# A CIN tower kernel: one of the three wide adds of each quarter chunk goes to an accumulating DMA

## The chip, the cores and the metric

One core of a Trainium2 chip runs the whole kernel. The metric is the device time of one execution in microseconds (us); less is better.

## What is computed

A recommendation tower with a batch of 512 rows. For each row, 64 embeddings of 16 numbers are gathered (`e`, 512x64x16). Three layers of a compressed interaction network (CIN) follow, each with 128 outputs; between them and the output stand three small dense layers. All is float32.

```
e = stack([tbl_f[ids[:, f]] for f in range(64)], axis=1)        # (512, 64, 16)
x_vec = e
for W, b in ((W0, b0), (W1, b1), (W2, b2)):
    z = einsum('bhd,bfd->bhfd', x_vec, e).reshape(B, h * f, d)
    x_vec = einsum('oc,bcd->bod', W, z) + b[None, :, None]
    outs.append(x_vec.sum(axis=2))
h = concatenate(outs + [dense_ctx], axis=1)                     # (512, 400)
h = relu(h @ W_top1 + b_top1)
h = relu(h @ W_top2 + b_top2)
y = h @ W_top3
```

The middle layer is the costly one: for each of the 8192 pairs (b, d) it contracts 128 x 64 products with W1.

## The kernel before

**Tiling.** The batch is cut into 16 chunks of 32 rows, so a chunk has 32 x 16 = 512 columns (b, d). A chunk is cut again into four quarters, called q in the code and here, of 128 columns each. TensorE takes the 128 columns of a q as the stationary side and W1 as the moving one, in 16 units (loop variable `u`, 64 in a chunk) of 4 fields x 128 outputs = 512 columns of PSUM. A unit is three matmuls (L662, L664, L666), since x1 and W1 are split into a high and a low float32r part. The result of a unit, y[column, field, output], must then be multiplied by e[column, field] and summed over the fields.

**Batches of four units.** Four units form a batch `j` (16 in a chunk, four in a q; `b = j % 4` is its number in the q). ScalarE evicts the first three units of a batch from three PSUM banks (`y_act_ps`), 12 activations of 128x128 with the scale e[column, field] (L427), into slot `b` of `batch_sb`, a tile of four slots of 128x1536. VectorE takes the fourth unit from one of two banks (`y_dve_ps`) with four instructions that multiply and add onto the first third of the same slot (L548). The semaphores `y_act` (three a batch) and `y_dve` (one a batch) tell that a slot is full.

**The wide adds.** When batch b = 1, 2 or 3 is done, VectorE makes one add of 128x1536 (L566): slot 0 plus slot 1 into `acc` for b = 1, then `acc` plus slot b. There are two `acc`, by the parity of q. The semaphore `added` counts these, `ADDS` = 3 a q.

**The fold.** GpSimd (POOL) waits for the last add of the q and folds the 1536 columns of `acc` to 128 in five adds (L341 three times, L345, L348), one after the other by the semaphore `folded`, and writes `x2t`. Between folds, GpSimd issues the gathers: 16 indirect DMAs a chunk (L323), four in each q, for the chunk three ahead (`AHEAD`). In program order a q is: four gathers, fold. Chunks 13 to 15 have no gathers to issue.

**Who waits for the slots.** ScalarE may write slot b of a q only when the add that read the slot in the q before is done (L422). TensorE needs a bank of `y_act_ps` that ScalarE has emptied before it writes it again, so the unit of batch j + 1 waits for that of batch j.

**The other work of TensorE.** Between the units stand, at fixed places of u, nine items of layer 0 for the next chunk (L595, `ITEM_AFTER`: u = 1, 6, 11 in the first q, 16, 22, 29 in the second, 37, 44 in the third, 51 in the fourth), two transposes (after u = 29), the products for layer 2 (L622, L628, `G_AFTER`: u = 20, 25, 30, 34) and, in each fourth chunk, 16 groups of eight matmuls of layer 2 (L643, `W2_AFTER`, six of them in the third q and ten in the fourth). VectorE makes the inputs `z` of the items (L504) from `xs`, which SyncE loads from DRAM.

The order on each engine is the order of the code. The loop over chunks is in `run_chunks`; `at(g, c, per_chunk, more)` is the value that a semaphore has after a number of chunks and `more` steps.

```
dve.wait_ge(y_act, at(g, c, 3 * BATCHES, 3 * j + 3))
dve.wait_ge(y_dve, at(g, c, BATCHES, j + 1))
```

Of the kernel before, what the change touches and what calls it, by code (L numbers as in the profile page):

```python
# [35 lines left out]
ALU = mybir.AluOpType  # L36
# [3 lines left out]
P = 128  # L40
# [6 lines left out]
GC = 4  # L47
# [8 lines left out]
NQ = NC // P  # L56
UF = NC // H
BATCHES = NQ * FIELDS // UF // 4
UNITS = 4 * BATCHES
PERQ = BATCHES // NQ  # L60


ADDS = 3
FOLD_WIDTHS = (6, 3, 1)
FOLD_STEPS = len(FOLD_WIDTHS) + 2
AHEAD = 3
# [4 lines left out]
GATHERS = CB // 2  # L71
# [21 lines left out]
def at(g, c, per_chunk, more):  # L93

    return GC * per_chunk * g + (per_chunk * c + more)


def cin_tower(nc, ids, table, dense_t, consts, params, b1_row, w0a, w0b, w1, w2, wt1, wt2, out):
    ctx = ExitStack()
    with ctx:  # L100
        def sb(name, shape, dt=F32):
            return ctx.enter_context(nc.sbuf_tensor(name, shape, dt))
# [4 lines left out]
        def sem(name):  # L107
            return ctx.enter_context(nc.semaphore(name))
# [8 lines left out]
        vmax = const_sb[:, GPQ + P:GPQ + P + 1]  # L117
        voff = const_sb[:, GPQ + P + 1:GPQ + P + 2]
        rows_sb = sb("rows_sb", [P, NCHUNK * GATHERS], I32)
        rows_chunk = sb("rows_chunk", [P, GC, GATHERS], I32)  # L120
        carrier = sb("carrier", [P, 1])
        xg = sb("xg", [P, GC, GATHERS * DIM])
        w0_sb = sb("w0_sb", [P, T0, H])
        w1h = sb("w1h", [P, FIELDS, H], F32R)
# [8 lines left out]
        batch_sb = sb("batch_sb", [P, PERQ, 3, NC])  # L133
# [77 lines left out]
        y_act = sem("y_act")  # L211
        y_dve = sem("y_dve")
        added = sem("added")
        folded = sem("folded")
        x0bd_ready = sem("x0bd_ready")
        s2_done = sem("s2_done")
# [12 lines left out]
        def run_chunks(eng, chunk):  # L229

            chunk(0, 0, 0)
            with eng.Fori(0, NG - 1) as g:
                for c in range(1, GC + 1):
                    chunk(g, c, None)
            for c in range(1, GC):
                chunk(NG - 1, c, GC * (NG - 1) + c)
# [75 lines left out]
        @block.gpsimd  # L312
        def _(pool):
            pool.wait_ge(rows_ready, 1)

            def gather(chunk, copies, s, fold_between=None):
                nc.gpsimd.tensor_copy(rows_chunk[:, s, :], rows_sb[:, bass.ds(GATHERS * chunk, GATHERS)])\
                    .then_inc(rows_copied, 1)
                pool.wait_ge(rows_copied, copies)

                nc.gpsimd.tensor_tensor(carrier[:], vmax, voff, ALU.add)
                for j in range(GATHERS):
                    nc.gpsimd.indirect_dma_start(  # L323
                        out=xg[:, s, j * DIM:(j + 1) * DIM], out_offset=None, in_=table,
                        in_offset=bass.IndirectOffsetOnAxis(ap=rows_chunk[:, s, j:j + 1], axis=0))\
                        .then_inc(gathered[s], 16)
                    if fold_between and j % (GATHERS // NQ) == GATHERS // NQ - 1:
                        fold_between(j // (GATHERS // NQ))

            for c in range(AHEAD):  # L330
                gather(c, c + 1, c)
            pool.wait_ge(b1_loaded, 16)

            def fold(g, c, q):

                par, x2 = q % 2, c % 2
                pool.wait_ge(added, at(g, c, ADDS * NQ, ADDS * (q + 1)))
                for n, width in enumerate(FOLD_WIDTHS):
                    if n > 0:
                        pool.wait_ge(folded, at(g, c, FOLD_STEPS * NQ, FOLD_STEPS * q + n))  # L340
                    nc.gpsimd.tensor_tensor(acc[:, par, 0:width, :], acc[:, par, 0:width, :],  # L341
                                            acc[:, par, width:2 * width, :], ALU.add).then_inc(folded, 1)
                n = len(FOLD_WIDTHS)
                pool.wait_ge(folded, at(g, c, FOLD_STEPS * NQ, FOLD_STEPS * q + n))
                nc.gpsimd.tensor_tensor(acc[:, par, 0, :], acc[:, par, 0, :], acc[:, par, 2, :], ALU.add)\  # L345
                    .then_inc(folded, 1)
                pool.wait_ge(folded, at(g, c, FOLD_STEPS * NQ, FOLD_STEPS * q + n + 1))
                nc.gpsimd.tensor_tensor(x2t[:, x2, q, :], acc[:, par, 0, :], b1_sb[:], ALU.add)\  # L348
                    .then_inc(folded, 1)

            def chunk(g, c, k):
                if not (k is not None and k + AHEAD >= NCHUNK):
                    s = (c + AHEAD) % GC
                    if k != 0:
                        pool.wait_ge(x0t_done, at(g, c, 1, 0))
                        pool.wait_ge(x0_stored[s], 32 * g + 32 * ((c + AHEAD) // GC))
                    gather(GC * g + c + AHEAD, GC * g + c + AHEAD + 1, s, lambda q: fold(g, c, q))
                else:
                    for q in range(NQ):
                        fold(g, c, q)  # L360

            run_chunks(pool, chunk)

        @block.scalar
        def _(act):
# [50 lines left out]
            def chunk(g, c, k):  # L416
                par = c % 2
                act.wait_ge(x0t_ready, at(g, c, 1, 1))
                for j in range(BATCHES):
                    q, b = j // PERQ, j % PERQ  # L420
                    if q > 0 or k != 0:
                        act.wait_ge(added, at(g, c, ADDS * NQ, ADDS * (q - 1) + max(b, 1)))  # L422
                    for i in range(3):
                        act.wait_ge(y_done, at(g, c, UNITS, 4 * j + i + 1))
                        for n in range(UF):
                            f = UF * (4 * b + i) + n
                            last = nc.scalar.activation(batch_sb[:, b, i, n * H:(n + 1) * H],  # L427
                                                        y_act_ps[i][:, n * H:(n + 1) * H], ACT.Copy,
                                                        scale=scale_of(par, q, f))
                        last.then_inc(y_act, 1)  # L430
                        for p in range(W2P - W2RING):
                            if c == GC and (W2_AFTER[p] + 1, W2_AFTER[p] + 2)[W2_AFTER[p] % 4 == 2] == 4 * j + i:
                                act.wait_ge(w2_used, W2P * g + p + 1)
                                load_w2(p + W2RING)
                    if k != 0 and j in COPY_G_AFTER:
                        if COPY_G_AFTER[j] == 0:
                            copy_s2(g, c)
                        copy_g(g, c, COPY_G_AFTER[j])
                    if k != NCHUNK - 1 and j == COPY_X0T_AFTER:
                        if k != 0:  # L440
                            act.wait_ge(x0bd_ready, at(g, c, NQ, 0))
                        copy_x0t(1 - par, at(g, c, 1, 2))
                    if k != NCHUNK - 1 and j == X1_AFTER:
                        make_x1(g, c)
                    if (c == GC or k == NCHUNK - 1) and j == 0:
                        for p in range(W2RING):
                            load_w2(p)
                    if c == GC and j == X3_AFTER:
                        copy_x3(g)

            run_chunks(act, chunk)

            act.wait_ge(added, ADDS * NQ * NCHUNK)
            for i in range(1, W2P // W2RING):
                n = W2RING * W2F
# [19 lines left out]
        def _(dve):  # L475
# [61 lines left out]
            def chunk(g, c, k):  # L537
                par = c % 2
                dve.wait_ge(x0t_ready, at(g, c, 1, 1))
                for j in range(BATCHES):  # L540
                    q, b = j // PERQ, j % PERQ
# [3 lines left out]
                    for n in range(UF):  # L545
# [3 lines left out]
                            out=slot, in0=y_dve_ps[j % 2][:, n * H:(n + 1) * H], scalar=scale_of(par, q, f),  # L549
                            in1=slot, op0=ALU.mult, op1=ALU.add)  # L550
                    last.then_inc(y_dve, 1)
                    if j in MAKE_ITEM_AFTER:
                        r = MAKE_ITEM_AFTER[j]
                        ahead = 1 if r < ZRING else 0
                        if not (k is not None and k + 1 + ahead >= NCHUNK):
                            make_item(g, c + ahead, r, False)
                    if b > 0:
                        dve.wait_ge(y_act, at(g, c, 3 * BATCHES, 3 * j + 3))
                        dve.wait_ge(y_dve, at(g, c, BATCHES, j + 1))
                        if b == 1:  # L560
                            if k != 0 or q > 1:
                                dve.wait_ge(folded, at(g, c, FOLD_STEPS * NQ, FOLD_STEPS * (q - 1)))
                        else:
                            dve.wait_ge(added, at(g, c, ADDS * NQ, ADDS * q + b - 1))
                        summed = acc[:, q % 2, :, :].rearrange("p (s f) o -> p s (f o)", f=UF)
                        nc.vector.tensor_tensor(summed, batch_sb[:, 0, :, :] if b == 1 else summed,  # L566
                                                batch_sb[:, b, :, :], ALU.add).then_inc(added, 1)
                    if k != 0:
                        for e in MAKE_BD_AFTER.get(j, ()):
                            make_bd(g, c, e)  # L570
# [206 lines left out]
```

## Time and profile before

| | |
|---|---|
| time, median of 3 runs | 1173.95 us (1172.79 to 1173.95) |
| the profiled execution: its time | 1182.47 us |
| the profiled execution: its span, first to last instruction | 1180.6 us |
| mean granted TensorE clock | 0.990 |
| TensorE busy | 1127.4 us (95%) |
| TensorE weight loads busy | 784.8 us (66%) |
| ScalarE busy | 909.9 us (77%) |
| VectorE busy | 859.2 us (73%) |
| GpSimd busy | 677.3 us (57%) |
| DMA queues of SyncE, ScalarE, GpSimd | 28.4%, 5.0%, 1.8% of the 16 DMA engines |

The profile is of one execution. A group of rows is headed by the line of the kernel; `busy` is the time in which the engine had that work, `mean ns` that of one instruction. A wait is put down to what ended it. Chain shares tell how much of the span each engine held when one follows the last instruction back from releaser to releaser: TensorE has 88% of it, ScalarE 6%.

### The profile page before, as it was taken

What the parts mean: (1) busy time and instruction counts of PE and PEld (TensorE: products, weight loads), DVE (VectorE), ACT (ScalarE), POOL (GpSimd) and SP (SyncE); (2) the same over time, 40 slices, a digit from 0 to 9 for tenths busy, and PEclk for the clock granted to TensorE, in tenths of its full rate; (3) what the DMA queues carried; (4) which work ended last, traced back from release to release, by engine and by line L of the source; (5) the groups of instructions that cost most, each with busy time, mean ns of one, the idle gap of its engine ahead of it and who ended that gap; (6) DMA issues with size and microseconds to landing.
All of it is one profiled execution on the core that took longest, in us unless ns stands there. A gap on an engine that the chain in (4) does not pass through costs nothing.

```text
span 1180.6 us, 18115 instructions
## 1 busy us (share of the span) xinstructions
PE 1127.4 (95%) x4468; PEld 784.8 (66%) x4468; DVE 859.2 (73%) x1468; ACT 909.9 (77%) x3205; POOL 677.3 (57%) x612
## 2 busy tenths in 40 slices
PE   0699999999999899999999999999999999999999
PEld 0267666666768667667767777667676876766646
DVE  4368878787885578888786567888787568878740
ACT  3068888888986589798987579888888578889941
POOL 7776858676765347768584444858676431323330
PEclk9999999999999899999999999999999999999989
DMA  6863333233436233333344533233343623311020
GB/s 229 180 144 96 74 79 91 70 78 85 110 79 147 59 93 74 79 75 92 77 109 98 129 75 77 65 85 77 79 109 78 164 67 76 76 52 50 1 107 1
DMA packets 63679, 105.76 MB, mean 90 GB/s; under 512 B 10673, under 2 KB 19761, under 8 KB 62674
## 3 DMA queue, kind: packets, MB, share of 16 engines
q1 hardware_dynamic: 47170, 85.55, 28.4%
q10 hardware_dynamic: 8208, 16.86, 5.0%
q0 software_dynamic: 8192, 2.11, 1.8%
q8 instruction: 43, 0.70, 0.3%
q14 instruction: 66, 0.54, 0.2%
HBM read 100.28 MB, written 4.20 MB: 88 GB/s over the span
## 4 chain that ended last, share of the span: by engine, by line
PE 88%; ACT 6%; DMA 2%; POOL 2%; issue 1%; SPq 0%; DVE 0%; ACTq 0%
PE acc L595 19%; PE y_act_ps L662 14%; PE y_act_ps L666 14%; PE y_act_ps L664 14%; ACT batch_sb L427 5%; PE small_ps L643 5%; PE g_ps L628 5%; PE y_dve_ps L666 5%; PE y_dve_ps L662 5%; PE y_dve_ps L664 5%; POOL xg L323 2%; DMA xs<-x_scratch 1%; PE small_ps L622 1%; PE y_act_ps L684 1%; DVE z L504 0%
## 5 line engine op out<-in xcount | busy, mean ns | idle before, releaser
L427 ACT ACTIVATE batch_sb<-y_act_ps,x0t_sb 128x128 f32<-128x128 f32 x3072 | 825.5, 440 | 166.3 <-PE y_act_ps L666 163.5
L341 POOL TENSOR_TENSOR acc<-acc 128x768 f32<-128x768 f32 (+2 forms) x192 | 236.3, 1231 | 375.2 <-DVE acc L566 365.0
L548 DVE SCALAR_TENSOR_TENSOR batch_sb<-y_dve_ps,x0t_sb,batch_sb 128x128 f32<-128x128 f32 x1024 | 287.6, 343 | 221.5 <-PE y_dve_ps L666 216.7
L323 POOL DMA_INDIRECT xg<-in_table,rows_chunk x256 | 343.8, 1343 | 70.8 <-issue 63.2
L662 PE MATMUL y_act_ps<-w1h,x1h 128*128 128x512 f32 x768 | 353.8, 461 | 8.7 <-issue 5.5
L666 PE MATMUL y_act_ps<-w1h,x1l 128*128 128x512 f32 x768 | 303.3, 395 | 0.0
L664 PE MATMUL y_act_ps<-w1l,x1h 128*128 128x512 f32 x768 | 301.5, 393 | 0.0
L595 PE MATMUL acc<-z,w_sb 128*128 128x512 f32 (+1 forms) x544 | 263.7, 606 | 10.8 <-DVE z L504 10.8
L566 DVE TENSOR_TENSOR acc<-acc,batch_sb 128x1536 f32<-128x1536 f32 x128 | 224.6, 1755 | 8.3 <-ACT batch_sb L427 1.0
L504 DVE TENSOR_TENSOR z<-xi,xs 128x1024 f32<-128x1024 f32 (+1 forms) x144 | 190.6, 1324 | 26.2 <-DMA xs<-x_scratch 24.9
L662 PEld LDWEIGHTS y_act_ps<-w1h,x1h 128*128 128x128 f32 x768 | 145.2, 189 | 89.7 <-issue 38.7
L664 PEld LDWEIGHTS y_act_ps<-w1l,x1h 128*128 128x128 f32 x768 | 145.5, 189 | 47.4 <-issue 24.4
L666 PEld LDWEIGHTS y_act_ps<-w1h,x1l 128*128 128x128 f32 x768 | 144.7, 188 | 33.1
L595 PEld LDWEIGHTS acc<-z,w_sb 128*128 128x128 f32 (+1 forms) x544 | 102.2, 191 | 96.3 <-issue 69.4
L662 PE MATMUL y_dve_ps<-w1h,x1h 128*128 128x512 f32 x256 | 126.3, 493 | 0.0
L566 DVE TENSOR_TENSOR acc<-batch_sb 128x1536 f32<-128x1536 f32 x64 | 114.6, 1791 | 4.0 <-ACT batch_sb L427 3.3
L666 PE MATMUL y_dve_ps<-w1h,x1l 128*128 128x512 f32 x256 | 101.1, 395 | 0.0
L664 PE MATMUL y_dve_ps<-w1l,x1h 128*128 128x512 f32 x256 | 100.7, 393 | 0.0
L401 ACT ACTIVATE g_sb<-g_ps 128x512 f32<-128x512 f32 x62 | 71.0, 1145 | 2.4 <-PE g_ps L628 2.4
L628 PE MATMUL g_ps<-x0bd,x2t 128*128 128x512 f32 x124 | 65.7, 612 | 0.6 <-ACT g_sb L401 0.6
L664 PEld LDWEIGHTS y_dve_ps<-w1l,x1h 128*128 128x128 f32 x256 | 48.5, 190 | 22.5 <-issue 14.4
L662 PEld LDWEIGHTS y_dve_ps<-w1h,x1h 128*128 128x128 f32 x256 | 48.5, 189 | 22.3 <-issue 14.4
(55 smaller groups left out, 505.5 us busy)
## 6 DMA issues: line engine op xcount, KB each, us to landing
xs<-x_scratch SPq DMA_DIRECT2D x256, 256.0 KB, 4.0
w_sb<-in_w ACTq DMA_DIRECT2D x52, 256.0 KB, 4.1
g_sb<-in_w SPq DMA_DIRECT2D x2, 2048.0 KB, 14.9
xg<-in_table,rows_chunk POOLq DMA_INDIRECT x256
x_scratch<-xg SPq DMA_DIRECT2D x32, 128.0 KB, 3.3
xi<-x_scratch SPq DMA_DIRECT2D x32, 128.0 KB, 2.7
batch_sb<-in_w ACTq DMA_DIRECT2D x3, 1024.0 KB, 7.1
xs<-x_scratch SPq DMA_DIRECT2D x16, 128.0 KB
```

The lines of the kernel that those rows point to most:

```text
L323: nc.gpsimd.indirect_dma_start(out=xg[:, s, j * DIM:(j + 1) * DIM], out_offset=None, in_=table, in_offset=bass.IndirectOffsetOnAxis(ap=row ...
L341: nc.gpsimd.tensor_tensor(acc[:, par, 0:width, :], acc[:, par, 0:width, :], acc[:, par, width:2 * width, :], ALU.add).then_inc(folded, 1)
L401: nc.scalar.activation(g_sb[:, :, b:b + GPQ].rearrange("p f b -> p b f"), bank[:].rearrange("p (b f) -> p b f", f=FIELDS), ACT.Copy).then_ ...
L427: last = nc.scalar.activation(batch_sb[:, b, i, n * H:(n + 1) * H], y_act_ps[i][:, n * H:(n + 1) * H], ACT.Copy, scale=scale_of(par, q, f))
L504: nc.vector.tensor_tensor(z[0:rows, r % ZRING, 0:tiles, :], xi[0:rows, par, :].unsqueeze(1).to_broadcast([rows, tiles, NC]), xs[0:rows, r ...
L548: last = nc.vector.scalar_tensor_tensor(out=slot, in0=y_dve_ps[j % 2][:, n * H:(n + 1) * H], scalar=scale_of(par, q, f), in1=slot, op0=ALU ...
L566: nc.vector.tensor_tensor(summed, batch_sb[:, 0, :, :] if b == 1 else summed, batch_sb[:, b, :, :], ALU.add).then_inc(added, 1)
L595: mm = nc.tensor.matmul(acc0[:], w0_sb[0:rows, t, :], z[0:rows, r % ZRING, n, :], start=(r == 0), stop=(r == ITEMS - 1 and n == len(tiles) ...
L628: nc.tensor.matmul(bank[:], x2t[:, par, q, :], x0bd[:, q % 2, :, :].rearrange("p b f -> p (b f)"), start=True, stop=True).then_inc(g_done, 1)
L662: nc.tensor.matmul(y_ps[:], x1h[:, par, cols], w1h[:, fs, :].rearrange("h f o -> h (f o)"), start=True, stop=False)
L664: nc.tensor.matmul(y_ps[:], x1h[:, par, cols], w1l[:, fs, :].rearrange("h f o -> h (f o)"), start=False, stop=False)
L666: nc.tensor.matmul(y_ps[:], x1l[:, par, cols], w1h[:, fs, :].rearrange("h f o -> h (f o)"), start=False, stop=True).then_inc(y_done, 1)
```

## The change

For each q, GpSimd now issues a DMA that reads slot 0 of `batch_sb` and adds it onto slot 1, 128x1536 float32, source and target both in SBUF (`add_slots`). It does so between its second and its third gather of the q, after a wait for the batches b = 0 and b = 1, a wait for the last `slots_awaited` and a small add into `slot_carrier`. The semaphore `slots_added` rises by 16 when it has landed. VectorE makes no wide add after b = 1 and b = 2; after b = 3 it makes two, slot 2 plus slot 3 into `acc`, and then `acc` plus slot 1, which waits for `slots_added`. ScalarE waits for `slots_added` of the q before when it starts b = 0, and for both adds of the q before when it starts b = 1; b = 2 and b = 3 have no wait of this kind.

```diff
-ADDS = 3
+ADDS = 2
...
+        slot_carrier = sb("slot_carrier", [P, 1])
...
+        slots_added = sem("slots_added")
+        slots_awaited = sem("slots_awaited")
...
-            def gather(chunk, copies, s, fold_between=None):
+            def gather(chunk, copies, s, add_between=None, fold_between=None):
...
+                    if add_between and j % (GATHERS // NQ) == 1:
+                        add_between(j // (GATHERS // NQ))
                     if fold_between and j % (GATHERS // NQ) == GATHERS // NQ - 1:
                         fold_between(j // (GATHERS // NQ))
...
+            def add_slots(g, c, q):
+
+                pool.wait_ge(y_act, at(g, c, 3 * BATCHES, 3 * (PERQ * q + 2)))
+                pool.wait_ge(y_dve, at(g, c, BATCHES, PERQ * q + 2))
+                if not (isinstance(g, int) and GC * g + c == 0 and q == 0):
+                    pool.wait_ge(slots_awaited, at(g, c, NQ, q))
+                nc.gpsimd.tensor_tensor(slot_carrier[:], vmax, voff, ALU.add).then_inc(slots_awaited, 1)
+                pool.dma_start(out=batch_sb[:, 1, :, :].rearrange("p s n -> p (s n)"),
+                               in_=batch_sb[:, 0, :, :].rearrange("p s n -> p (s n)"), accum_op=ALU.add)\
+                    .then_inc(slots_added, 16)
...
-                    gather(GC * g + c + AHEAD, GC * g + c + AHEAD + 1, s, lambda q: fold(g, c, q))
+                    gather(GC * g + c + AHEAD, GC * g + c + AHEAD + 1, s, lambda q: add_slots(g, c, q),
+                           lambda q: fold(g, c, q))
                 else:
                     for q in range(NQ):
+                        add_slots(g, c, q)
                         fold(g, c, q)
...
-                    if q > 0 or k != 0:
-                        act.wait_ge(added, at(g, c, ADDS * NQ, ADDS * (q - 1) + max(b, 1)))
+                    if (q > 0 or k != 0) and b == 0:
+                        act.wait_ge(slots_added, at(g, c, 16 * NQ, 16 * q))
+                    elif (q > 0 or k != 0) and b == 1:
+                        act.wait_ge(added, at(g, c, ADDS * NQ, ADDS * q))
...
-                    if b > 0:
+                    if b == PERQ - 1:
                         dve.wait_ge(y_act, at(g, c, 3 * BATCHES, 3 * j + 3))
                         dve.wait_ge(y_dve, at(g, c, BATCHES, j + 1))
-                        if b == 1:
-                            if k != 0 or q > 1:
-                                dve.wait_ge(folded, at(g, c, FOLD_STEPS * NQ, FOLD_STEPS * (q - 1)))
-                        else:
-                            dve.wait_ge(added, at(g, c, ADDS * NQ, ADDS * q + b - 1))
+                        if k != 0 or q > 1:
+                            dve.wait_ge(folded, at(g, c, FOLD_STEPS * NQ, FOLD_STEPS * (q - 1)))
                         summed = acc[:, q % 2, :, :].rearrange("p (s f) o -> p s (f o)", f=UF)
-                        nc.vector.tensor_tensor(summed, batch_sb[:, 0, :, :] if b == 1 else summed,
-                                                batch_sb[:, b, :, :], ALU.add).then_inc(added, 1)
+                        nc.vector.tensor_tensor(summed, batch_sb[:, 2, :, :], batch_sb[:, 3, :, :], ALU.add)\
+                            .then_inc(added, 1)
+                        dve.wait_ge(added, at(g, c, ADDS * NQ, ADDS * q + 1))
+                        dve.wait_ge(slots_added, at(g, c, 16 * NQ, 16 * (q + 1)))
+                        nc.vector.tensor_tensor(summed, summed, batch_sb[:, 1, :, :], ALU.add).then_inc(added, 1)
```

The order on GpSimd, one q inside the loop over chunks. Before (line 323 is the gather, 341 the fold's first adds):

```order
L323 DMA xg<-in_table,rows_chunk 128x16 x4
L337 REGISTER_ALU
L341 TENSOR_TENSOR acc<-acc 128x768 [waits added]
L340 REGISTER_ALU
L341 TENSOR_TENSOR acc<-acc 128x384 [waits folded]
```

The same place in the changed program, whose lines are numbered on from there (326 is the gather, 345 and 346 are the carrier and the accumulating DMA, 357 the fold's first add):

```order
L326 DMA xg<-in_table,rows_chunk 128x16 x2
L341 REGISTER_ALU
L342 REGISTER_ALU [waits y_act]
L344 REGISTER_ALU [waits y_dve]
L345 TENSOR_TENSOR slot_carrier<-const_sb 128x1 [waits slots_awaited]
L346 DMA batch_sb<-batch_sb 128x1536
L326 DMA xg<-in_table,rows_chunk 128x16 x2
L353 REGISTER_ALU
L357 TENSOR_TENSOR acc<-acc 128x768 [waits added]
```

The four gathers of a q now stand on both sides of the accumulating DMA, and two of them stand between the fold of the q before and this DMA.

The order on VectorE, the last batch of the first q (b = 3) and what follows it. Before (548 is the eviction, 566 the wide add, 532 an operand of the layer 2 products):

```order
L548 SCALAR_TENSOR_TENSOR batch_sb<-y_dve_ps,x0t_sb,batch_sb 128x128 x3
L558 REGISTER_ALU
L559 REGISTER_ALU [waits y_act]
L564 REGISTER_ALU [waits y_dve]
L566 TENSOR_TENSOR acc<-acc,batch_sb 128x1536 [waits added]
L532 TENSOR_TENSOR x0bd<-x0t_sb,const_sb 128x512
```

In the changed program (568 is the eviction, 583 and 587 the wide adds):

```order
L568 SCALAR_TENSOR_TENSOR batch_sb<-y_dve_ps,x0t_sb,batch_sb 128x128 x3
L578 REGISTER_ALU
L579 ISA [waits y_act]
L581 ISA [waits y_dve]
L583 TENSOR_TENSOR acc<-batch_sb 128x1536 [waits folded]
L585 ISA
L587 TENSOR_TENSOR acc<-acc,batch_sb 128x1536 [waits slots_added,added]
L552 TENSOR_TENSOR x0bd<-x0t_sb,const_sb 128x512
```

Both wide adds now stand behind the last eviction of the q, and the second of them waits for the DMA with the evictions of the next q behind it.

## Rows read from the trace of the kernel before

**Rows 1.** The page, busy time: engine, us, share, instructions.
```profile
PE 1127.4 (95%) x4468; PEld 784.8 (66%) x4468; DVE 859.2 (73%) x1468; ACT 909.9 (77%) x3205; POOL 677.3 (57%) x612
```

**Rows 2.** Windows, one chunk's q: us; PE, PEld, DVE, ACT, POOL busy; PEclk; DMA share, GB/s.
```profile
741.08:756.70 15.62, 15.62 (x60) 10.57 (x58) 13.35 (x24) 12.87 (x50) 13.54 (x11) 1.00 0.28 70
756.70:776.62 19.92, 19.92 (x77) 13.48 (x76) 16.06 (x25) 16.44 (x58) 14.93 (x12) 1.00 0.35 89
776.62:791.95 15.33, 15.33 (x60) 10.90 (x58) 11.69 (x21) 13.60 (x48) 8.71 (x9) 1.00 0.30 72
791.95:805.25 13.30, 13.26 (x54) 9.66 (x53) 12.05 (x23) 12.75 (x49) 8.57 (x8) 1.00 0.31 80
```

**Rows 3.** Waits over the span: who waited for whom, us, times, longest.
```profile
POOL acc L341 <- DVE acc L566: 365.0, 56, 14.1
...
PE small_ps L603 <- DMA xg<-in_table,rows_chunk: 30.5, 1, 30.5
...
PE acc L595 <- DVE z L504: 10.8, 6, 7.2
```

**Rows 4.** Timeline of VectorE, end of a q: start, us, line, operation, idle before.
```profile
776.82 1.13 DVE L548 SCALAR_TENSOR_TENSOR batch_sb<-y_dve_ps,x0t_sb,batch_sb 128x128 f32<-128x128 f32 x4 [1.14 <-PE y_dve_ps L666]
777.86 1.22 DVE L504 TENSOR_TENSOR z<-xi,xs 128x1024 f32<-128x1024 f32 x1
779.00 1.75 DVE L566 TENSOR_TENSOR acc<-acc,batch_sb 128x1536 f32<-128x1536 f32 x1
```

**Rows 5.** Groups of GpSimd by shape: count, busy us, mean ns, idle before.
```profile
L323 POOL DMA_INDIRECT xg<-in_table,rows_chunk x256 | 343.8, 1343 | 70.8 <-issue 63.2
L341 POOL TENSOR_TENSOR acc<-acc 128x768 f32<-128x768 f32 x64 | 119.6, 1869 | 365.1 <-DVE acc L566 365.0
L341 POOL TENSOR_TENSOR acc<-acc 128x384 f32<-128x384 f32 x64 | 86.4, 1351 | 5.0
L348 POOL TENSOR_TENSOR x2t<-acc,b_sb 128x128 f32<-128x128 f32 x64 | 35.0, 546 | 5.0
L345 POOL TENSOR_TENSOR acc<-acc 128x128 f32<-128x128 f32 x64 | 33.5, 523 | 5.0
L341 POOL TENSOR_TENSOR acc<-acc 128x128 f32<-128x128 f32 x64 | 30.3, 473 | 5.0
L321 POOL TENSOR_TENSOR carrier<-const_sb 128x1 f32<-128x1 f32 x16 | 14.9, 928 | 1.3
L317 POOL COPY rows_chunk<-rows_sb 128x16 int32 x12 | 13.4, 1113 | 0.4 <-issue 0.4
```

**Rows 6.** Timeline of GpSimd, a fold and the gathers behind it.
```profile
780.83 3.45 POOL L341 TENSOR_TENSOR acc<-acc 128x768 f32<-128x768 f32 x3 [7.20 <-DVE acc L566]
...
785.51 0.96 POOL L323 DMA_INDIRECT xg<-in_table,rows_chunk  x1
...
788.31 1.36 POOL L323 DMA_INDIRECT xg<-in_table,rows_chunk  x1 [0.30 <-issue]
```

**Rows 7.** Timeline, first chunk: its last gather, and SyncE's store that waits for it.
```profile
28.15 0.94 POOL L323 DMA_INDIRECT xg<-in_table,rows_chunk  x1 [0.30 <-issue]
...
30.41 1.34 SPq L260 DMA_DIRECT2D x_scratch<-xg  x2
```

**Rows 8.** DMA issues: KB each, median us from issue to landing.
```profile
batch_sb<-in_w ACTq DMA_DIRECT2D x3, 1024.0 KB, 7.1
...
xs<-in_wt SPq DMA_DIRECT2D x1, 768.0 KB, 4.8
...
const_sb<-in_consts ACTq DMA_DIRECT2D x1, 69.0 KB, 2.4
```

**Rows 9.** TensorE behind an idle stretch: timeline, then a window with its clock.
```profile
397.14 0.49 PE L662 MATMUL y_act_ps<-w1h,x1h 128*128 128x512 f32 x1 [3.12 <-issue]
...
398.00:405.00 7.00, 7.00 (x16) 0.52 0.02 2
```

**Rows 10.** Chain of waits: one of the 16 groups of layer 2 matmuls in a fourth chunk.
```profile
360.35 0.89 PE small_ps L643 x8
```

## The prediction

> **What bounds the kernel now.** I read the busy table first, then windows over single stretches, then the waits, then the timelines of VectorE and GpSimd at the end of a q. TensorE is busy 95% of the span, VectorE 73% [rows 1]. The windows say more than the average: the four q of a chunk take 15.6, 19.9, 15.3 and 13.3 us, together 64.2 us, and TensorE is busy in 64.1 of them at the full clock, while VectorE has 53.1 us of work and GpSimd 45.7 [rows 2]. So in the steady part nothing but TensorE's own work sets the pace. Of its 53 us outside busy time, 30.5 are a wait for the first gathers and 10.8 for the first `z` [rows 3]. GpSimd waits 365 us in total for VectorE's last wide add of a q, in 56 of 64 q [rows 3]; that wait is slack which the change will spend.
>
> **What the change takes away: nothing on the path.** 64 wide adds of 1.75 us [rows 4] leave VectorE, 112 us. VectorE waits for TensorE between evictions [rows 4], and TensorE does not wait for VectorE in the steady part. I count this at nothing; its cover is TensorE's own work, and were TensorE the faster one, up to 112/16 = 7 us a chunk could count.
>
> **What it adds: a loop between three engines.** Follow one q. The second wide add of q-1 ends. Only then can GpSimd fold q-1. Only behind that fold come two gathers and the DMA of q. Only when that DMA has landed may VectorE make the second add of q, and ScalarE write slot 0 in q+1. In the kernel before, ScalarE's slot 0 was free two batches earlier and GpSimd was in no such circle. The loop's length, step by step:
> - second wide add: 1.7 us [rows 4];
> - fold: 1.87 + 1.35 + 0.47 + 0.52 + 0.55 = 4.8, with four gaps of under 0.1, 5.0 us [rows 5]; the one on the timeline takes 4.7 to the first gather [rows 6];
> - two gathers, start of the first to start of the third: 2.8 us [rows 6]; by the mean of 1.34 plus 0.28 idle it would be 3.2 [rows 5]. I take 2.8, and 0.15 to get there;
> - the waits and `slot_carrier`: 0.35 us. The like carrier has a mean of 0.93 [rows 5], the upper end;
> - issue of the accumulating DMA: no row shows it. An indirect DMA of as many rows takes 0.96 [rows 6]; twice that, for reading two streams, is 1.9. I take 1.2;
> - flight of the DMA: the largest unknown. A gather that ends at 29.09 lets SyncE's store start at 30.41, so 1.3 us pass with almost no data [rows 7]. A plain load of 768 KB, the same size, lands in 4.8 us and one of 69 KB in 2.4 [rows 8], so the bytes cost 2.4. The lower end is then 1.3 + 2.4 = 3.7. The accumulate must also read its target, so I double the bytes: 1.3 + 5.0 = 6.3, my value, as the nearest row is the load of the same size. The upper end: 1024 KB that landed in 7.1 [rows 8] gives 4.7 us for its bytes, 3.5 for 768 KB, and two and a half times that with 1.3 is 10;
> - two releases: 0.1.
>
> Sum: 1.7 + 5.0 + 2.95 + 0.35 + 1.2 + 6.3 + 0.1 = **17.6 us**, from 13.9 (shortest of each: fold 4.5, gathers 2.65 in all, issue 0.95, flight 3.7) to 23.1 (longest of each). In the first q of a chunk a copy (1.1) and a carrier (0.9) are added [rows 5]; less contended, 1.3, so 18.9.
>
> The Trainium skill (page DMA: Bandwidth & Descriptors, section Anatomy of one DMA) fits a DMA issued by GpSimd as 2 us plus the bytes at 436 GB/s, an estimate of 3.8 us for these 768 KB, near my lower end. By it the loop would be 15.1 us and the time about 1218 us. No run here shows such a DMA, and the fit is for loads; the same page (Rules for kernel authors) says that an accumulate reads its destination first, which speaks for the doubled bytes.
>
> **What TensorE can absorb.** While ScalarE waits for the DMA, TensorE can fill the three free banks, then needs the first one back. A unit is about 0.72 us (16 units and one item of 1.7 in 13.3 us [rows 2]), so a batch is 2.9; ScalarE drains a bank in 1.1 us (12.75 us for 12 banks [rows 2]). The slack is 2.9 - 1.1 = 1.8, some 2.5 with an item in between. On the other side, the last wide add ends 1.1 + 1.75 + 1.7 = 4.6 us behind TensorE's last unit, 1.2 more where an item of VectorE lies between [rows 4], while the DMA lands 1.7 before that end. The two nearly cancel (4.6 - 1.7 = 2.9 against 2.5), so a q can be no shorter than the loop, plus about 0.8 in the third and fourth q, whose predecessors have such an item. A long q lends nothing to the next one, since the loop starts anew from its last add.
>
> **The sum.** Per full chunk: 18.9, 19.9 (the second q is longer than the loop), 18.4, 18.4 = 75.6 against 64.2, so +11.4.
> - nine chunks (1 to 12 without the three with layer 2): 9 x 11.4 = 103;
> - chunk 0, where no fold precedes: +8;
> - the three chunks with layer 2: 16 groups of 0.89 us [rows 10], six in the third q and ten in the fourth, make those 20.7 and 22.2 long, above the loop. Only the first q pays: 3 x 3.3 = 10;
> - chunks 13 and 14 have no gathers, the loop is 14.8: +2.6 each, 5;
> - chunk 15, where ScalarE rather than TensorE is the slowest at about 13 us a q: +6.
>
> Total +132 us on the profiled execution's 1182.5 us, so 1314; the median of the runs shown is 8.5 us below it, which gives 1174 + 132 = **1306 us** for the median.
>
> **Moves with no price of their own.** The third and fourth gather of a q, the store and loads behind them: they serve a chunk three ahead, and GpSimd's work per q (5.0 + 6.2 + 1.6 = 12.8 us) stays under 17.6. The added traffic is 64 x 768 KB; with 5 us of all DMA engines per q the share rises from 0.3 [rows 2] to about 0.6. The loads of `xs` then land later, and their ring of three slots covers that; if it did not, `z` would be late and TensorE's wait at L595 would grow. ScalarE's wait at b = 1 for both adds comes a batch behind the one for the DMA and is covered by it.
>
> **Rivals.**
> A. *The flight is short* (3.7 us or less, loop 14 to 15 us). For it: the load of the same size [rows 8]. Against it: the second read. Only the fourth q, 13.3 us, then pays about 2 us, 10 times, and a little in the first q: 1174 + 21 = 1195 us; with all else at its shortest, 1188. Chance 0.17.
> B. *Not slower.* The mechanism is that the DMA lands before ScalarE has ended the last batch of the q, because VectorE's freed time lets folds and gathers run without the shared slow spells (a gather takes 0.96 to 1.36 [rows 6] but 1.34 in the mean, a fold 4.5 instead of 5.0). It decides at a loop of 12.5 us at the fourth q, that is, with every other step at its shortest, a flight of 2.3 us. Below that the time is 1174 us, or some 2 us less where chunk 15 is bound by ScalarE. Against it: 2.3 us is under what 69 KB take [rows 8]. Chance 0.10.
> C. *The accumulate is much slower than its bytes* (flight 9 us and over, loop 20.3). For it: other DMAs hold 0.28 to 0.35 of the engines beside it [rows 2], and no row tells what the adding costs; against it, nothing but the plain loads. Then every full chunk costs 21.6 + 3 x 20.3 = 82.5, +18.3; layer 2 chunks +6.4, the two without gathers +8, chunk 15 +17: 178 + 19 + 17 + 17 = +231, 1405 us; at a flight of 10 it is 1435. Chance 0.22.
> D. *The clock falls too.* Behind an idle stretch of 3.1 us TensorE ran for 7 us at a granted clock of 0.52, the 1.2 GHz level [rows 9], which costs 3.3 us. My stalls are 2.8 to 4.7 us long. Where the next q has room inside the loop this costs nothing (15.6 + 3.3 is 18.9); only if the second q begins slow does it add 3.3 a chunk, 13 times 3.3 = 43: 1349 us. Chance 0.11, inside my range.
>
> My forecast, stalls in three of four q by a loop of 16.5 to 19.5 us, has the remaining 0.40.
>
> **How the numbers follow.** The predicted time is that of the forecast, 1306 us. The range goes down to A and up to C: 1188 to 1435 us, which leaves out B and the far tail of C, with less than 2 in 10. A measurement of this kernel tells about 0.2% (2 us) from no change. Slower by more than that are the forecast, A, C and D, 0.90; of B's 0.10, 0.06 are within 0.2% and 0.04 faster.
>
> **What would show it.** In the changed profile: ScalarE's L427 group (renumbered) waits for a DMA of `batch_sb`, some 45 times, 1 to 5 us each; TensorE's share falls to about 86%; the windows of a chunk show q of about 18 us, the second about 20 and least changed; GpSimd's wait for the wide add stays, as it now ends with the DMA; the issue table shows the landing of the 768 KB. The prediction is wrong if ScalarE never waits for the DMA (B), if TensorE waits for `z` (the loads are late), or if a q of 18 us has a DMA that landed early, so that another wait holds it.

## The result and the profile after

The changed kernel takes 1288.5 us (median of 4 runs, 1281.3 to 1291.4) against 1173.4 us for the one before (4 runs, 1172.2 to 1174.0): a ratio of 1.097, 95% interval 1.093 to 1.102. It is 115 us slower, where 132 were forecast. The profiled execution took 1291.36 us, its span is 1289.5 us, and its mean granted clock 0.974.

The busy table of the changed kernel, one line per page:

```profile
PE 1172.2 (91%) x4468; PEld 788.3 (61%) x4468; DVE 752.0 (58%) x1404; ACT 907.9 (70%) x3205; POOL 689.8 (53%) x740
```

VectorE lost 107 us of work, as intended [rows 1], and TensorE became idle for 117 us instead of 53. The waits over the span, who waited for whom, total, times, longest:

```profile
ACT batch_sb L447 <- DMA batch_sb<-batch_sb: 142.6, 51, 6.2
...
PE y_act_ps L682 <- ACT batch_sb L447: 61.4, 32, 4.8
...
PE acc L615 <- DVE z L524: 10.1, 6, 7.5
```

The first two lines are the new thing: ScalarE waits for the accumulating DMA 51 times (63 q have one before them), and TensorE waits for ScalarE's banks, 61 us in steps of up to 4.8. The last line is as before ([rows 3]: 10.8 us), and VectorE's own wait for `xs` is 24.0 us against 24.9, so the added DMA traffic did not make `z` late.

The four q of one full chunk, cut at the same units of TensorE as [rows 2], but in the order third, fourth, then first and second of the next chunk:

```profile
781.85:797.22 15.37, 15.37 (x59) 10.91 (x58) 10.10 (x20) 13.68 (x48) 8.27 (x10) 1.00 0.31 79
797.22:813.30 16.08, 14.60 (x54) 9.15 (x52) 12.83 (x23) 12.51 (x49) 10.48 (x12) 1.00 0.57 123
813.30:832.47 19.17, 16.56 (x59) 10.46 (x58) 10.71 (x21) 12.91 (x50) 11.94 (x15) 1.00 0.53 107
832.47:853.60 21.13, 20.18 (x77) 13.41 (x76) 12.58 (x23) 16.40 (x58) 11.59 (x12) 1.00 0.63 142
```

Together 71.75 us against 64.17: in these windows the third q is untouched (15.37 against 15.33), the fourth costs 2.8 more, the first 3.5, the second 1.2. A stall falls into the q behind the late DMA. TensorE is not busy in 5.0 of the 7.6 us. The other 2.6 are busy time that has grown (66.7 us against 64.1) at a granted clock of 1.00 throughout. The timeline of TensorE shows how: behind the stall that ends at 802.98, the units into `y_act_ps` start 1.03 us apart, where those ahead of it (797.22, 797.90, 798.58) start 0.68 apart.

```profile
804.01 0.50 PE L682 MATMUL y_act_ps<-w1h,x1h 128*128 128x512 f32 x1
...
805.04 0.50 PE L682 MATMUL y_act_ps<-w1h,x1h 128*128 128x512 f32 x1
```

ScalarE empties three banks in 3.20 us there, 1.07 each: with a batch to catch up, it sets the pace for a while, and the slower matmuls count as busy. So the 61 us of waiting are not the whole price of the stalls.

The loop can be read step by step. GpSimd and VectorE in the fourth q, start and duration, with the idle time before:

```profile
803.62 4.31 POOL L357 TENSOR_TENSOR acc<-acc 128x768 f32<-128x768 f32 x3 [4.21 <-DVE acc L587]
...
809.15 0.97 POOL L326 DMA_INDIRECT xg<-in_table,rows_chunk  x1
...
811.39 0.20 POOL L345 TENSOR_TENSOR slot_carrier<-const_sb 128x1 f32<-128x1 f32 x1
811.53 0.99 POOL L346 DMA_DIRECT2D batch_sb<-batch_sb  x1
```

```profile
801.77 1.76 DVE L587 TENSOR_TENSOR acc<-acc,batch_sb 128x1536 f32<-128x1536 f32 x1 [0.94 <-DMA batch_sb<-batch_sb]
...
818.76 1.76 DVE L587 TENSOR_TENSOR acc<-acc,batch_sb 128x1536 f32<-128x1536 f32 x1 [1.95 <-DMA batch_sb<-batch_sb]
```

ScalarE's slot 0 of the next q and TensorE's next unit that needs a bank:

```profile
818.77 6.30 ACT L447 ACTIVATE batch_sb<-y_act_ps,x0t_sb 128x128 f32<-128x128 f32 x24 [3.93 <-DMA batch_sb<-batch_sb]
...
819.96 0.51 PE L682 MATMUL y_act_ps<-w1h,x1h 128*128 128x512 f32 x1 [2.46 <-ACT batch_sb L447]
```

From one second add to the next, 801.77 to 818.76: 1.8 us the add, 5.5 the fold and the way to the gather, 2.2 two gathers, 0.15 the carrier, and 7.2 from the start of the DMA's issue to its landing, 17.0 us in all. The DMA is not equally fast everywhere: over its 64 issues the landing comes after 5.6 to 10.5 us, 7.1 in the median. Where a second add waits for it in chunks 1 to 12, it is 6.0 to 6.5 us in the third q of the full chunks, 7.1 to 9.5 in their fourth and 8.1 to 9.3 in the first. ScalarE, which had ended the q before, starts its slot 0 at 818.77, after 3.93 us of waiting for this DMA; TensorE's next unit that needs a bank waits 2.46 us for ScalarE.

GpSimd's DMA queue (packets, MB, share of the 16 engines' span; it had 1.8% before), and the issue table's line for the new DMA (KB, median us from issue to landing):

```profile
q0 software_dynamic: 17408, 52.45, 21.8%
...
batch_sb<-batch_sb POOLq DMA_DIRECT2D x64, 768.0 KB, 7.1
```

### The profile page after: what moved, and what is told of

Its sections match the earlier page's. It is cut to its first block and busy times, and to the rows that moved or that the text cites. A ratio compares the mean times of both kernels' runs of the same rounds, so it can differ in the third digit from the quotient of the medians.

```text
span 1289.5 us, 18050 instructions
## 1 busy us (share of the span) xinstructions
PE 1172.2 (91%) x4468; PEld 788.3 (61%) x4468; DVE 752.0 (58%) x1404; ACT 907.9 (70%) x3205; POOL 689.8 (53%) x740
## 3 DMA queue, kind: packets, MB, share of 16 engines
q1 hardware_dynamic: 47170, 85.55, 24.9%
q0 software_dynamic: 17408, 52.45, 21.8%
## 5 line engine op out<-in xcount | busy, mean ns | idle before, releaser
L357 POOL TENSOR_TENSOR acc<-acc 128x768 f32<-128x768 f32 (+2 forms) x192 | 242.3, 1262 | 456.1 <-DVE acc L587 446.1
L682 PE MATMUL y_act_ps<-w1h,x1h 128*128 128x512 f32 x768 | 365.9, 476 | 74.8 <-ACT batch_sb L447 61.4
L326 POOL DMA_INDIRECT xg<-in_table,rows_chunk x256 | 283.7, 1108 | 70.4 <-issue 60.9
L686 PE MATMUL y_act_ps<-w1h,x1l 128*128 128x512 f32 x768 | 308.5, 402 | 0.0
L684 PE MATMUL y_act_ps<-w1l,x1h 128*128 128x512 f32 x768 | 308.2, 401 | 0.0
L524 DVE TENSOR_TENSOR z<-xi,xs 128x1024 f32<-128x1024 f32 (+1 forms) x144 | 186.4, 1295 | 24.8 <-DMA xs<-x_scratch 24.0
L684 PEld LDWEIGHTS y_act_ps<-w1l,x1h 128*128 128x128 f32 x768 | 149.2, 194 | 40.8 <-issue 21.5
L686 PEld LDWEIGHTS y_act_ps<-w1h,x1l 128*128 128x128 f32 x768 | 148.5, 193 | 34.6
L587 DVE TENSOR_TENSOR acc<-acc,batch_sb 128x1536 f32<-128x1536 f32 x64 | 112.5, 1758 | 55.5 <-DMA batch_sb<-batch_sb 54.2
L346 POOL DMA_DIRECT2D batch_sb<-batch_sb x64 | 64.9, 1014 | 0.8 <-issue 0.8
```

Of the source, the lines that this page charges most:

```text
L326: nc.gpsimd.indirect_dma_start(out=xg[:, s, j * DIM:(j + 1) * DIM], out_offset=None, in_=table, in_offset=bass.IndirectOffsetOnAxis(ap=row ...
L524: nc.vector.tensor_tensor(z[0:rows, r % ZRING, 0:tiles, :], xi[0:rows, par, :].unsqueeze(1).to_broadcast([rows, tiles, NC]), xs[0:rows, r ...
L587: nc.vector.tensor_tensor(summed, summed, batch_sb[:, 1, :, :], ALU.add).then_inc(added, 1)
L682: nc.tensor.matmul(y_ps[:], x1h[:, par, cols], w1h[:, fs, :].rearrange("h f o -> h (f o)"), start=True, stop=False)
L684: nc.tensor.matmul(y_ps[:], x1h[:, par, cols], w1l[:, fs, :].rearrange("h f o -> h (f o)"), start=False, stop=False)
L686: nc.tensor.matmul(y_ps[:], x1l[:, par, cols], w1h[:, fs, :].rearrange("h f o -> h (f o)"), start=False, stop=True).then_inc(y_done, 1)
```

## The experiments

Theory L is the loop of the prediction. Its rivals are F (the DMA's flight is late whenever it is issued), T (the added traffic), W (the new waits by themselves) and M (VectorE's adds moved to the end of the q). Every kernel was timed in rounds with the kernel before on the same chip; the ratios are to that. In these rounds the kernel before had medians of 1173.4 us (the result), 1179.7 (runs 1 to 4) and 1176.1 (runs 5 to 8), and single executions from 1170 to 1184, the longer ones at a lower mean clock. So a difference of medians between rounds is uncertain by some 5 us; the ratios are the safer measure. To compare chunks I use the time between the starts of VectorE's last wide adds of successive q, read from the timelines of VectorE.

**1. The DMA ahead of the two gathers.**

```diff
-                    if add_between and j % (GATHERS // NQ) == 1:
-                        add_between(j // (GATHERS // NQ))
...
                 for j in range(GATHERS):
+                    if add_between and j % (GATHERS // NQ) == 0:
+                        add_between(j // (GATHERS // NQ))
                     nc.gpsimd.indirect_dma_start(
```

> Theory L, the loop: the wide add of q-1 ends, then fold, two gathers, accumulating DMA, second wide add of q, and ScalarE's slot 0 hangs on it. Here the accumulating DMA is issued straight behind the fold, ahead of the two gathers, so the loop loses their 2.3 us: from q of 17.0 and 18.1 us (fourth and first) to about 14.7 and 15.8, the second and third q back at their own length of 19.9 and 15.3. A chunk goes from 71.8 to about 65.7 us, the time to about 1195 us (1185 to 1210). Rival F, the flight alone: the DMA takes 6 to 8 us from whenever it is issued and lands late in any case; then 1280 us or more. Rival T, the traffic: the added 50 MB slow everything; then 1288 us as well, since the bytes are the same.

Measured: 1233.2 us, ratio 1.046 (1.041 to 1.051). Moving one DMA issue by 2.3 us gives back 55 us of the 115 (60 by the ratios), with the same bytes, waits and instructions. This rules out T and F, each as the whole cause. But the time is 38 us above the 1195 expected and outside the range given. ScalarE still waited 81 us for the DMA, 37 times, and a new wait stands on TensorE, for the weights of layer 2:

```profile
PE small_ps L663 <- DMA w_sb<-in_w: 5.2, 5, 2.1
```

The kernel before and the changed kernel do not have it. It comes only in the three chunks with layer 2. In the first of them ScalarE issues four of the loads between 380.11 and 387.28, spaced as in the kernel before, the accumulating DMA is issued beside them at 381.17, and from 383 to 388 the DMA engines are full (a share of 1.07); TensorE starts again at 391.02. So a small part of T is real where the DMA starts earlier.

**2. The DMA behind all four gathers.**

```diff
-                    if add_between and j % (GATHERS // NQ) == 1:
+                    if add_between and j % (GATHERS // NQ) == GATHERS // NQ - 1:
```

> The accumulating DMA is issued behind all four gathers of the q, ahead of the fold. Theory L: two more gathers in the loop, +2.4 us for each q of chunks 0 to 12 but the second, which has 1 to 2 us of room, and nothing in chunks 13 to 15 where no gathers stand: 13 x 3 x 2.4 = 94, less what the layer 2 chunks hide, so about 1365 us (1345 to 1385). Rivals F and T: DMA, bytes and waits are the same, so 1288 us, at most 20 more.

Measured: 1400.0 us, ratio 1.190 (1.184 to 1.196), clock 0.924. The direction is L's, the size is 35 us more than expected. Windows from second add to second add over the second q, here of chunks 9 and 10 (length, TensorE busy, clock), show where most of it comes from:

```profile
846.40:867.29 20.89, 20.63 (x81) 1.00 0.49 113
928.62:952.74 24.12, 22.92 (x77) 0.86 0.37 84
```

The same work takes 20.9 us at the full clock and 24.1 where it began at the lower one. The second q is the one longer than the loop, so a slow start cannot hide there; this is the mechanism of rival D. It is 24 us long in eight chunks (1 to 4, 7, 8, 10, 11) and 20.9 in the others, 3.0 to 3.3 us each time, some 26 of the 35 us.

**3. The DMA with hardly any bytes.**

```diff
-                pool.dma_start(out=batch_sb[:, 1, :, :].rearrange("p s n -> p (s n)"),
-                               in_=batch_sb[:, 0, :, :].rearrange("p s n -> p (s n)"), accum_op=ALU.add)\
+                pool.dma_start(out=batch_sb[:, 1, 0, 0:H], in_=batch_sb[:, 0, 0, 0:H], accum_op=ALU.add)\
```

> The accumulating DMA adds only the first 128 of the 1536 columns of slot 0 onto slot 1 (64 KB instead of 768 KB); the other columns of slot 0 are left out of the sum. All instructions, waits and their order stay. Theory L: issue to landing falls from 7.1 to about 3 us, the loop from 16-18 to 12.5-14 us, so only the fourth q is touched: 1180 us (1173 to 1192). Rival W, the waits: if the new waits and the work on GpSimd themselves hold the pace, whatever the DMA carries, the time stays above 1230 us.

Measured: 1217.9 us, ratio 1.034 (1.029 to 1.039). Both expectations miss: the time falls by 71 us, yet 42 us stay with a DMA of 64 KB (40 by the ratio). The timelines of GpSimd and VectorE in the fourth q say why:

```profile
832.75 1.00 POOL L346 DMA_DIRECT2D batch_sb<-batch_sb  x1
...
837.00 1.76 DVE L586 TENSOR_TENSOR acc<-acc,batch_sb 128x1536 f32<-128x1536 f32 x1 [1.16 <-DMA batch_sb<-batch_sb]
```

From issue to landing the thin accumulate takes 4.25 us, not the 3 I had assumed, and the loop is 14.45 us (822.55 to 837.00), more than the fourth q's 13.3. ScalarE waited 3.2 us there. Each full chunk's first q also takes 17.0 us or more, where run 5 below has 15.5 in most. So even an almost empty DMA closes the loop too late.

**4. The fold behind the DMA of the next q.** GpSimd issues the DMA of q as soon as batches 0 and 1 are done, then folds q-1, then issues the four gathers.

```diff
+            def add_and_fold(g, c, k, q):
+                add_slots(g, c, q)
+                if q > 0:
+                    fold(g, c, q - 1)
+                elif k != 0:
+                    fold(g, c - 1, NQ - 1)
...
-                    gather(GC * g + c + AHEAD, GC * g + c + AHEAD + 1, s, lambda q: add_slots(g, c, q),
-                           lambda q: fold(g, c, q))
+                    gather(GC * g + c + AHEAD, GC * g + c + AHEAD + 1, s, lambda q: add_and_fold(g, c, k, q))
...
+            fold(NG - 1, GC - 1, NQ - 1)
```

> The full DMA, but GpSimd issues the one of q as soon as batches 0 and 1 of q are done, and folds q-1 only behind it: the fold, and with it the wide add of q-1, no longer stands between two DMAs, so there is no loop. Theory L: the DMA is issued some 7 to 9 us into the q and lands 7 us later, at 14 to 16 us, which only the fourth q (13.3 us) misses by no more than the slack of 2.5 us: 1176 to 1190 us. Rival F (flight alone) and rival T (traffic): 1280 us or more. A fourth way: the fold of the fourth q now ends about 14 us into the next chunk, where its layer 2 product is wanted 20 us in; were that late, TensorE would wait at small_ps once a chunk and the time be 1200 us or more.

Measured: 1221.9 us, ratio 1.037 (1.032 to 1.041). Breaking the loop gives back 67 us (71 by the ratios), so L holds for the larger part, and it misses by 32 us: the DMA costs time without the loop too. ScalarE still waits 64 us for it, 35 times, and TensorE 4.8 us, four times, for the `w_sb` loads, as in run 1. On GpSimd the wait ahead of the DMA is now for the batches, so the DMA starts as early as its inputs allow:

```profile
866.23 1.02 POOL L343 TENSOR_TENSOR slot_carrier<-const_sb 128x1 f32<-128x1 f32 x1 [3.69 <-DVE batch_sb L572]
```

**5. The fold behind, and the thin DMA.** Both edits, 3 and 4, in one kernel.

> The kernel with the fold behind the DMA, with the DMA cut to 128 of 1536 columns (the other columns of slot 0 are left out). It has neither the loop nor most of the flight. If fold_behind's remaining loss (1222 us) was the flight of 7 us from a DMA that is issued only when b = 1 is done, it falls to that of two_adds, 1190 to 1200 us. If it was the waits or GpSimd's order, it stays above 1212 us.

Measured: 1175.6 us, ratio 0.9995 (0.997 to 1.002): no loss at all, better than expected. With neither the loop nor the bytes' flight, all new waits, the carriers, 64 DMA issues and the moved adds cost nothing that can be measured. W is out, and the 46 us between this run and the one before (43 by the ratios) come from the bytes. That is more than their flight: the late `w_sb` loads are gone here, and so are most of the low clocks. Between the two profiled executions lie 48 us; chunks 5, 6 and 9, in each of which run 4 has the clock at its lower level for 6.8 us, hold 20 of them, some 15 more than three other full chunks. The runs do not part flight, traffic and clock any further.

**6. No DMA, two adds at the end.** The DMA, its carrier and the waits for it are gone; slot 0 is left out of the sum.

```diff
-                        act.wait_ge(slots_added, at(g, c, 16 * NQ, 16 * q))
+                        act.wait_ge(y_dve, at(g, c, BATCHES, PERQ * (q - 1) + 1))
...
-                        dve.wait_ge(slots_added, at(g, c, 16 * NQ, 16 * (q + 1)))
```

> The changed kernel without the accumulating DMA, its carrier and its waits: VectorE still makes its two wide adds together after b = 3, ScalarE still waits for both before it writes slot 1 of the next q, slot 0 is left out of the sum, and ScalarE's slot 0 waits only for VectorE's eviction of the q before. All runs with a DMA showed the second q 1.2 us longer (20.8 against 19.6), even the one with the thin DMA. Theory M, the adds moved to the end: the second add of the second q ends 1.2 us later behind an item, ScalarE waits for it at slot 1, so the second q stays 20.8 and the time is about 1192 us (1186 to 1200). Without M (all of the loss comes from the DMA and its waits): 1174 us.

Measured: 1181.0 us (10 runs), ratio 1.005 (1.003 to 1.008). Neither value. The second q shows 20.8 us between adds here, but the fourth shows 13.3 where the kernel before has 15.1, and a full chunk 64.3 as before: the longer second q was only a later last add, an error of mine in reading the intervals, so M as I had put it is out. Some 5 us remain that run 5, with the same adds, does not have; ScalarE waited for the adds 26 us here and 20 us there, and in neither did TensorE wait for ScalarE by more than 3 us. The profiles show one place where the two differ: the first q behind the first two chunks with layer 2 takes 20.2 and 20.7 us here and 17.4 both times there. At its start stands an idle stretch of TensorE for which the profile shows no releaser, 2.6 and 3.1 us here (with the clock at its lower level for 3.4 us each time) against 1.3 us twice there at the full clock. The kernel before has it too [rows 9]. So the adds need not be the cause; why the stretch is shorter in run 5 stays open.

**7. One add less, nothing moved.** The kernel before with `ADDS = 2`; VectorE adds slots 1 and 2 after b = 2 and slot 3 after b = 3, slot 0 is left out.

```diff
-                    if b > 0:
+                    if b > 1:
...
-                        nc.vector.tensor_tensor(summed, batch_sb[:, 0, :, :] if b == 1 else summed,
+                        nc.vector.tensor_tensor(summed, batch_sb[:, 1, :, :] if b == 2 else summed,
```

> The kernel before with one wide add less: VectorE adds slot 1 and slot 2 after b = 2 and slot 3 after b = 3, and slot 0 is left out of the sum. No DMA is added and nothing else is moved, so this is what 112 us less work on VectorE is worth by itself. Theory L says TensorE sets the pace and the saving is worth nothing: 1173 us (1170 to 1177). If VectorE's load did bound some stretch, it would be 1165 us or less.

Measured: 1174.1 us (10 runs), ratio 0.9985 (0.9956 to 1.0015). What the change takes from VectorE is worth nothing even when it is free.

**8. A plain copy instead of the accumulate.**

```diff
-                               in_=batch_sb[:, 0, :, :].rearrange("p s n -> p (s n)"), accum_op=ALU.add)\
+                               in_=batch_sb[:, 0, :, :].rearrange("p s n -> p (s n)"))\
```

> The changed kernel with a plain copy of slot 0 onto slot 1 instead of the accumulate, by the same queue, at the same place, of the same 768 KB; slot 1's own values are lost from the sum. If the second read is what the accumulate costs, as the prediction had it (5.0 us against 2.4 for the bytes), the landing falls from 7.1 to about 4.7 us and the time to about 1240 us (1228 to 1255). If the read of the target is hidden, landing and time stay at 7 us and 1288 us.

Measured: 1241.7 us, ratio 1.055 (1.051 to 1.060). The queue and the issue table of this kernel:

```profile
q0 software_dynamic: 17408, 52.45, 13.1%
...
batch_sb<-batch_sb POOLq DMA_DIRECT2D x64, 768.0 KB, 4.9
```

The copy lands in 4.9 us where the accumulate takes 7.1, and the queue's share of the engines falls from 21.8% to 13.1%. The expectation holds in both numbers. The issue on GpSimd is shorter as well, 0.58 us against 0.99 (medians), so 0.4 of the 2.2 us may lie there.

**The account.** The thin DMA inside the loop costs 42 us (1217.9 against some 1176), moving the bytes once 24 more (1241.7), and the accumulate over the copy 47 more (1288.5): 113 us (40, 25 and 49 by the ratios). None of the kernels is faster than the one before. The best full version is the one with the fold behind (1222 us), and by run 7 even a DMA without any cost would only equal the kernel before, since TensorE alone sets its pace.

## Why the prediction was right, and where it was not

- *TensorE bounds, VectorE's saving is worth nothing*: right, shown by run 7.
- *The loop*: right, as runs 1, 2 and 4 show; it was 15.8, 17.0 and 18.1 us in the third, fourth and first q shown, by the intervals of the second add, against 17.6 forecast. Two gathers took 2.2 us in the fourth q and 2.9 in the first, against 2.8, and carrier with waits 0.15 instead of 0.35. A gather's mean went from 1.34 [rows 5] to 1.11 us in the changed profile. That this comes of VectorE's wide adds no longer falling beside the gathers is likely, and no run shows it.
- *Issue and flight*: 7.5 us forecast, 7.1 measured in the median, and that is luck: two errors cancel. The part without bytes was taken from a gather [rows 7] as 1.3 after an issue of 1.2; the thin accumulate shows 4.25 (3.5 in the median of run 5). The bytes were priced at 5.0 us and cost about 3 to 3.6. And one flight was taken for all q, where the landing comes after 5.6 to 10.5 us. That the accumulate costs more than a move of the same bytes was right (run 8), by 2.2 us rather than 2.6.
- *Rival A, the short flight, 1195 us*: the time of such a case was wrong. Run 3 has 4.25 us from issue to landing, close to the 4.9 of A, and takes 1218 us. The loss per full chunk is about 3 us instead of 2.2, and about 5 in a layer 2 chunk, where I had next to nothing.
- *Which q pay*: here lie the steps that failed. By the intervals of the last adds in the two profiles, the nine full chunks lost 70 us where 103 were forecast, chunk 0 lost 8.7 (8), the three chunks with layer 2 17 (10), chunks 13 and 14 7 (5), chunk 15 2 (6), and the start and the end, taken as nothing, 5. Together 109 us in the profile against 132. So 33 us too much in the full chunks were in part made good by terms that were too small, which is luck as well.
- *The full chunk*: it was to take 75.6 us and took 73.8 in the mean (72.0 to 77.1), 16 us over nine chunks. The third q was to take 18.4 us and took 15.8 to 16.3. Its loop was short (DMA landed in about 6 us), and the 0.8 us added for an item of VectorE did not show. The fourth took 16.9 to 19.2 (18.4 forecast), the second 20.8 (19.9), the first 17.9 to 19.1 (18.9) apart from chunks 5 and 9. In the windows the third q was the least changed, not the second.
- *The full chunk of the kernel before*: it was taken as 64.2 us in all nine. Chunks 5 and 9 of that profile took 73.0 and 72.2, as their first q holds the idle stretch and the low clock of [rows 9]. With the change they took 74.5 and 77.1. So these two had little left to lose, the other 17 us.
- *Rival B, not slower*: it did not happen, and run 5 shows its condition, no loop and no bytes.
- *Rival C*: the median flight was not slow.
- *Rival D, the clock*: it did happen in part. The mean clock went from 0.990 to 0.974, and windows of 10 us show TensorE below full speed in some eleven places. Mostly it seems to cost little, as said, because the next stall shrinks: a first q with such a place takes 17.9 to 19.1 us in chunks 1 to 4, 7, 8, 11 and 12, against 18.0 and 18.1 in chunks 6 and 10 without one. Chunks 5 and 9 (20.9 and 23.5 us) and run 2 are the cases where it does cost.
- *Markers*: ScalarE waited 51 times for the DMA, by up to 6.2 us (45 times and up to 5 forecast), and the landing was in the issue table. TensorE's share was to fall to 86% and fell to 91%. The step was to keep its 1127 us of busy time; it became 1172. The lower clock explains at most half of these 45 us: a mean of 0.974 over 1289.5 us, against 0.990 over 1180.6, makes 67 us at the lower level instead of 24, and so up to 22 us more. The rest fits the time in which ScalarE sets TensorE's pace behind a stall: in the chunk shown, busy time grows by 2.6 us at the full clock, and over the whole profile the first matmuls of a unit into `y_act_ps` went from 461 to 476 ns while those into `y_dve_ps` stayed at 493 and 492.

The Trainium skill's fit for a DMA issued by GpSimd (page DMA: Bandwidth & Descriptors, section Anatomy of one DMA) gives an estimate of 3.8 us for these bytes, and the prediction worked out a time of 1218 us by it. The copy of run 8 lands in 4.9 us from the start of its 0.6 us issue, 1.1 above it; the accumulate's 7.1 is 3.3 above it, and the measurement decides.

## What to carry to other kernels

Before work is taken off an engine, take it out without replacement once (run 7): if that wins nothing, no cheaper way to do it can. When a transfer is put between two engines, look for a path from its landing back to its next issue. Here fold and gathers on the issuing engine closed a loop as long as a q, and each microsecond of it was paid dozens of times, while moving the issue by two instructions was worth 55 us.

## What the runs showed of the hardware

An accumulating DMA of 768 KB within SBUF, issued by GpSimd, landed in 7.1 us in the median (5.6 to 10.5), a plain copy of the same bytes in 4.9 (3.5 to 8.9), and one that accumulates only 64 KB in 3.5 (2.3 to 5.6, run 5). The three differ by less than the bytes alone suggest: twelve times the bytes for twice the time. GpSimd's own issue was about 1.0 us in the full and in the thin case, and 0.58 for the copy.

TensorE's clock did not answer to the length of a stall alone. Two windows of the changed kernel, each from the end of a stall (4.82 us before the first, 2.46 before the second):

```profile
139.20:146.20 7.00, 6.95 (x18) 0.70 0.00 0
819.90:826.90 7.00, 6.80 (x24) 1.00 0.00 1
```

But another stall of 2.48 us, at 211 us, was followed by a window with a clock of 0.83 over 10 us. In the kernel before, 2.4 and 3.1 us were followed by the 1.2 GHz level for 6 to 7 us [rows 9]. What decides between the cases is open.
